# First pass of a fused token-mixer, delta-rule and expert kernel: the turns of the input moved two sequences ahead, into the last four groups of a sequence, and one wide part in each group

## The chip, the cores and the metric

The kernel runs on one NeuronCore of a Trainium2 chip. The metric is the device time of one execution in microseconds (us), the median of several runs. Engines are named as in the profile: PE is TensorE's matmul side and PEld its weight loads, DVE is VectorE, ACT is ScalarE, POOL is GpSimd, SP is the engine that issues the DMAs here.

## What is computed

The input is `x` (16 sequences, 512 rows, 256 x 4 values) and a text of 32 rows for each. A token projection contracts both last axes of `x`, and the text is put behind it, so each of the 16 sequences has 544 rows of 256 channels, `h`:

```python
h = einsum('bhid,oi,od->bho', x, weighted_sum, weight)
h = concatenate([h, txt], axis=1)
h = h + delta_rule_attention(layernorm(h), ...)
h = h + latent_attention_and_experts(layernorm(h), ...)
```

The delta rule is what matters here. It projects q, k and v, runs a causal convolution of 4 taps and SiLU over each, and then treats the sequence in chunks of 32 rows: in each tile of rows it inverts a triangular matrix for each of the 4 heads (`inv`), and it carries a state `S` from chunk to chunk:

```python
u_adj = u_i - w_i @ S
o_i = q_i @ S + attn @ u_adj
S = S + k_i.T @ u_adj
```

## The kernel before

All arithmetic is float32. There are three passes over the 16 sequences, with the results between them in DRAM: the first makes `h` and the delta rule's output, the second (long convolutions) and the third (gate, attention, experts) follow. The change touches only the first pass.

**Two kinds of work in the first pass.** For each sequence there is the *delta chain*: the inverse of each of five tiles (four of 128 rows, the last of 32) by repeated squaring, and 17 chunks of 32 rows. It is a chain: PE makes a product, ACT or DVE copies or combines it, PE makes the next. Its PE lines are 900 (products of keys), 907 and 927 (transposes), 917 (squares), 932 (product with R), 941 and 944 (u and w), 958, 965, 970 and 975 (the chunks). The other kind is the *front*, which needs no result of the chain. Its parts, in order: `turn` k = 0 to 8 (PE transposes `x`, lines 829 and 834, through banks 0 and 1; ACT copies each to `xT`, line 1413), `project` (16 matmuls of 128x512, line 840), `mean` (PE line 847, DVE 1785, ACT square 1424), `squares` (PE 853, ACT root 1427), four `recip` pieces (DVE 1795 and a product), twelve `qkv` pieces (PE 860, each with half a convolution on DVE, line 1814, and a SiLU on ACT, line 1442, after each second one), `beta` (PE 867, ACT sigmoid 1445), `bturn` (PE 873), `short` (six DVE pieces). `turned` parts (PE 885) transpose the sequence's own q, k, v and short convolution for the chain.

**How they are woven.** `delta_groups` (line 101) cuts the chain of one sequence into 42 groups, 0 to 41: groups 0 to 7 invert tile 0, groups 8 to 39 hold one piece of a chunk each and the inverse of the next tile, and groups 40 and 41 are the one chunk of the 32-row tile. The 32-row tile is inverted in groups 32 to 39, so its matmuls are small. `placed` (line 121) writes by hand which front part goes into which group, for PE, ACT and DVE each. `schedule` (line 175) makes the order of one sequence's body from it: in each group first the chain's parts, then the front's. Each engine works through its list in order. Parts placed with 1 belong to the next sequence, parts placed with 0 to the own one. Before the first body the front of sequence 0 runs alone (line 988 on PE, 1538 on ACT, 1912 on DVE), and the body of the last sequence has no front.

In the kernel before, the nine turns stand in groups 0 to 3 (two, two, two, three), the sixteen `project` matmuls in groups 4 to 12 (two in a group, one in two of them), `mean` in 14, `squares` in 17, `recip` on DVE in 18 to 21, `qkv` in 21 to 32, `beta` in 33 and 34, `bturn` in 37. Groups 38 to 41 have no wide part.

**Waits around the parts.** Turn k waits for the copy of turn k - 2, and the first for the `betan` of the sequence before (PE), the end of its convolutions (ACT: `xT` and the convolution's `z` share memory) and the store of its `h` (ACT, last turn). `project` waits for all nine copies; `recip` for the root; `qkv` 0 for the first two `recip` pieces; line 965 waits for DVE's 1896, which waits for 958. On SP, the load of the `x` after next waits for the last turn of the next one, and behind it in SP's queue stand the eight `TZD` transfers and the stores of the body.

Of the kernel before, what the change touches and what calls it, by code (L numbers as in the profile page):

```python
# [26 lines left out]
CONV = 4  # L27
# [93 lines left out]
def placed():  # L121


    pe, act, dve = ([[] for _ in DELTA] for _ in range(3))

    def put(engine, n, *part):
        engine[n].append(part)

    for n, (t, what) in ((0, (0, "s")), (1, (1, "k")), (2, (1, "q")), (3, (1, "v")), (4, (1, "s")), (5, (2, "s")),
# [3 lines left out]
        own = int(n >= 28)  # L133
        put(pe, n, own, "turned", t, what)
        put(act, n, own, "turned", t, what)
        if what == "q":
            put(dve, n + 1, own, "turned", t, what)
            put(act, n + 2, own, "root", t)
            put(dve, n + 3, own, "root", t)
    for k in range(9):  # L140
        put(pe, min(k // 2, 3), 1, "turn", k)
        put(act, min(k // 2, 3), 1, "turn", k)
    for n in range(2 * 8):
        put(pe, 4 + n * 9 // 16, 1, "project", n // 8, n % 8)
        put(act, 4 + n * 9 // 16, 1, "project", n // 8, n % 8)
    put(pe, 14, 1, "mean")
    put(dve, 15, 1, "mean")
    put(act, 16, 1, "mean")
    put(pe, 17, 1, "squares")
    put(act, 17, 1, "squares")  # L150
    for k in range(4):
        put(dve, 18 + k, 1, "recip", k)
    put(act, 21, 1, "recip", 3)
    for n in range(6):
        for a in range(2):
            put(pe, 21 + 2 * n + a, 1, "qkv", n, a)
            put(act, 21 + 2 * n + a, 1, "qkv", n, a)
            for j in (2 * a, 2 * a + 1):
                put(dve, 23 + 2 * n + a, 1, "conv", n, j)
        put(act, 25 + 2 * n, 1, "conv", n, CONV - 1)  # L160
    for a in range(2):
        put(pe, 33 + a, 1, "beta", a)
    put(act, 36, 1, "beta", 1)
    put(pe, 37, 1, "bturn")
    put(act, 37, 1, "bturn")
    for n in range(2 * FIRS[0]):
        put(dve, 35 + n, 1, "short", n // 2, n % 2)
    return pe, act, dve


PLACED = placed()
FRONT = [[part[1:] for group in engine for part in group if part[0]] for engine in PLACED]


def schedule(engine, front):

    order = []
    for n, group in enumerate(DELTA):
        order += [("delta",) + part for part in group]
        order += [part for part in PLACED[engine][n] if front or not part[0]]  # L180
    return order


# [65 lines left out]
def build(nc, x, txt, consts, tokw, tokws, wqn, wlat, weights, out, nseq=B):  # L249
    ctx = ExitStack()  # L250
    with ctx:
# [8 lines left out]
        def signal(name, per, start=0):  # L260
            return Signal(ctx.enter_context(nc.semaphore(name)), per, start, stage[0])
# [205 lines left out]
        xT_ps = signal("xT_ps", 9)  # L467
# [142 lines left out]

        block = ctx.enter_context(nc.Block())
        nloads = len(WEIGHTS) + 5
        ON_PE, ON_ACT_A, ON_DVE = (schedule(engine, True) for engine in range(3))
        LAST_PE, LAST_ACT, LAST_DVE = (schedule(engine, False) for engine in range(3))

        def turned_at(t, what):

# [15 lines left out]
        def _(sp):  # L633
# [10 lines left out]
            def load_x(i):  # L644
                sp.dma_start(xs.rearrange("p t i d -> p t (i d)"),
                             x[i].rearrange("(t p) i d -> p t (i d)", p=P)).then_inc(x_in.sem, 16)
                sp.dma_start(xt, txt[i]).then_inc(x_in.sem, 16)

            def store_h(i):
                sp.wait_ge(*tok_out(i, KB))  # L650
                sp.wait_ge(*xT_done(i, 9))
                sp.dma_start(hD[i], hx.rearrange("p b l -> p (b l)")).then_inc(h_out.sem, 16)
                sp.wait_ge(*a_norm(i, 2))
                sp.dma_start(hnD[i], hna.rearrange("p b l -> p (b l)")).then_inc(hn_out.sem, 16)
# [27 lines left out]
                             zeros[0:VROWS - WIN - L]).then_inc(pad_out.sem, 16)  # L682
            for b in range(KB):
                sp.dma_start(WRD[P * b:P * b + P], wr[:, b, :, :]).then_inc(wr_out.sem, 16)
            store_h(0)
            sp.wait_ge(wr_out.sem, 16 * KB)
            sp.wait_ge(*xT_ps(0, 9))
            load_x(1)
            for i in range(nseq):
                if i + 2 < nseq:  # L690
                    sp.wait_ge(*xT_ps(i + 1, 9))
# [100 lines left out]
        def _(pe):  # L792
# [187 lines left out]
            def body(i, order):  # L980

                for what, *k in order:
                    if what == "delta":
                        delta(i, *k)
                    else:
                        front(i + what, *k)

            for part in FRONT[0]:
                front(0, *part)
            for i in range(nseq - 1):  # L990
                body(i, ON_PE)
            body(nseq - 1, LAST_PE)


            for half in range(2):
                pe.wait_ge(v_in.sem, 16 * 2 * nseq * (half + 1))
                for g, (c0, c1) in enumerate(groups):
                    n = half * ngroup + g
# [387 lines left out]
        def _(act):  # L1386
# [136 lines left out]
            def prepare_a(function):  # L1523
                A(scrap[:, 15:16], K["eps5"], function)

            def body(i, order):

                act.wait_ge(*S_done(i, 0))
                act.wait_ge(*o_ps(i, 0))
                A(Sb[:, 0], Sb[:, 0], ACT.Copy, scale=0.0).then_inc(S_done.sem, 1)  # L1530
                for what, *k in order:
                    if what == "delta":
                        delta(i, *k)
                    else:
                        front(i + what, *k)

            prepare_a(ACT.Sqrt)
            for part in FRONT[1]:
                front(0, *part)
            for i in range(nseq - 1):  # L1540
                body(i, ON_ACT_A)
            body(nseq - 1, LAST_ACT)


            def window(half, g):
# [183 lines left out]
        def _(dve):  # L1729
# [174 lines left out]
            def body(i, order):  # L1904

                for what, *k in order:
                    if what == "delta":
                        delta(i, *k)
                    else:
                        front(i + what, *k)  # L1910

            for part in FRONT[2]:
                front(0, *part)
            for i in range(nseq - 1):
                body(i, ON_DVE)
            body(nseq - 1, LAST_DVE)


            def window(half, g):
# [304 lines left out]
            for t in range(T):  # L2224
                n = NT[t]
# [237 lines left out]
```

## Time and profile before

| what | value |
|---|---|
| median of 3 runs | 6242.94 us (6242.37 to 6245.31) |
| the profiled execution's own time | 6240.29 us |
| its span in the trace | 6238.2 us |
| PE busy | 5428.3 us, 87% of the span |
| PEld busy | 4216.5 us, 68% |
| DVE busy | 3498.9 us, 56% |
| ACT busy | 2422.7 us, 39% |
| POOL busy | 1326.8 us, 21% |
| mean granted clock of TensorE | 0.911 |

The profile is that of one execution. Matmuls are pipelined and their ends are modelled, so one that starts back to back with the next overlaps it slightly in the rows; the distance from start to start is the better measure. An idle time in brackets is that of the engine just before the row's instructions, with the work that ended it. The clock column is the share of full clock (2.4 GHz) that TensorE was granted: 0.50 is 1.2 GHz. The first pass ends at about 2320 us.

### The profile page before, as it was taken

What the parts mean: (1) busy time and instruction counts of PE and PEld (TensorE: products, weight loads), DVE (VectorE), ACT (ScalarE), POOL (GpSimd) and SP (SyncE); (2) the same over time, 40 slices, a digit from 0 to 9 for tenths busy, and PEclk for the clock granted to TensorE, in tenths of its full rate; (3) what the DMA queues carried; (4) which work ended last, traced back from release to release, by engine and by line L of the source; (5) the groups of instructions that cost most, each with busy time, mean ns of one, the idle gap of its engine ahead of it and who ended that gap; (6) DMA issues with size and microseconds to landing.
All of it is one profiled execution on the core that took longest, in us unless ns stands there. A gap on an engine that the chain in (4) does not pass through costs nothing.

```text
span 6238.2 us, 95058 instructions
## 1 busy us (share of the span) xinstructions
PE 5428.3 (87%) x37976; PEld 4216.5 (68%) x37976; DVE 3498.9 (56%) x6361; ACT 2422.7 (39%) x6323; POOL 1326.8 (21%) x1031
## 2 busy tenths in 40 slices
PE   3999999999999974459899889989988998998898
PEld 2777777777777763346667667666766766676676
DVE  4444555444455530256675666667566666756664
ACT  2555555555555530123432432343243234324323
POOL 0000000000000000033442442343244234324423
PEclk7999999899999976679999999999999999999999
DMA  3111111111111037400000000000000000000000
GB/s 111 59 47 43 61 43 43 43 61 49 43 61 43 29 84 201 109 22 26 12 22 29 17 14 29 26 12 22 29 16 15 29 26 12 22 29 15 16 29 5
DMA packets 225638, 250.45 MB, mean 40 GB/s; under 512 B 77840, under 2 KB 195856, under 8 KB 222512
## 3 DMA queue, kind: packets, MB, share of 16 engines
q1 hardware_dynamic: 225200, 244.37, 12.5%
q8 instruction: 304, 4.98, 0.3%
q14 instruction: 134, 1.10, 0.1%
HBM read 162.15 MB, written 98.96 MB: 42 GB/s over the span
## 4 chain that ended last, share of the span: by engine, by line
PE 73%; DVE 14%; ACT 7%; SPq 3%; issue 2%; POOL 1%; DMA 1%; POOLq 0%; DVEq 0%; ACTq 0%
PE PS L1292 7%; PE PS L932 4%; PE PS L1355 4%; PE PS L1127 4%; PE PS L917 4%; PE PS L1210 4%; PE PS L840 3%; DVE arena L2061 3%; PE PS L1221 3%; PE PS L965 3%; PE PS L860 3%; PE PS L1164 2%; PE PS L1057 2%; ACT arena L1616 2%; PE PS L1009 2%
## 5 line engine op out<-in xcount | busy, mean ns | idle before, releaser
L1616 ACT ACTIVATE arena<-PS,arena 128x256 f32<-128x256 f32 (+4 forms) x1088 | 573.3, 543 | 390.8 <-DVE arena L2061 384.9
L2319 POOL TENSOR_SCALAR arena<-arena 128x100 f32<-128x100 f32 x17 | 8.2, 485 | 2654.9 <-DVE arena L2234 2652.4
L1889 DVE TENSOR_TENSOR arena<-arena,PS 128x512 f32<-128x512 f32 (+1 forms) x320 | 193.8, 606 | 530.7 <-PE PS L932 529.5
L1127 PE MATMUL PS<-arena 64*128 64x256 f32 (+3 forms) x2048 | 391.3, 491 | 100.3 <-ACT arena L1616 77.3
L1210 PEld LDWEIGHTS PS<-cst,arena 128*128 128x128 f32 (+1 forms) x2880 | 324.6, 145 | 191.7 <-issue 116.1
L1210 PE MATMUL PS<-cst,arena 128*128 128x128 f32 (+1 forms) x2880 | 400.5, 289 | 60.1 <-ACT arena L1616 31.7
L2061 DVE TENSOR_REDUCE arena<-PS 128x2 f32<-128x1024 f32 (+4 forms) x416 | 443.3, 1066 | 14.3
L1695 ACT ACTIVATE arena<-PS 128x272 f32<-128x272 f32 x288 | 114.5, 397 | 723.8 <-PE PS L1292 723.8
L2087 DVE COPY arena<-PS 128x512 f32<-128x512 f32 (+1 forms) x544 | 347.5, 682 | 37.2 <-PE PS L1210 35.5
L1355 PE MATMUL PS<-arena,w_wd 128*128 128x272 f32 x1152 | 332.2, 415 | 0.5 <-DVE arena L2179 0.5
L1292 PE MATMUL PS<-arena,w_wg 128*128 128x272 f32 x1152 | 324.2, 405 | 0.0
L932 PE MATMUL PS<-arena 128*128 128x128 f32 (+1 forms) x2560 | 309.8, 265 | 12.2 <-ACT arena L1494 12.2
L917 PE MATMUL PS<-arena 128*128 128x128 f32 (+1 forms) x2560 | 306.6, 264 | 8.9 <-ACT arena L1490 8.9
L1292 PE MATMUL PS<-arena,w_wu 128*128 128x272 f32 x1152 | 312.8, 394 | 0.0
L932 PEld LDWEIGHTS PS<-arena 128*128 128x128 f32 (+1 forms) x2560 | 276.4, 179 | 42.3 <-ACT arena L1494 24.9
L917 PEld LDWEIGHTS PS<-arena 128*128 128x128 f32 (+1 forms) x2560 | 278.0, 178 | 34.6 <-issue 26.5
L2303 POOL TENSOR_TENSOR arena<-arena 128x640 f32<-128x640 f32 (+9 forms) x400 | 294.1, 735 | 31.3
L1127 PEld LDWEIGHTS PS<-arena 64*128 64x128 f32 x2048 | 165.8, 201 | 183.1 <-ACT arena L1616 106.0
L2323 POOL TENSOR_TENSOR arena<-arena 128x100 f32<-128x100 f32 x17 | 278.0, 16353 | 2.8 <-POOL arena L2320 0.4
L1292 PEld LDWEIGHTS PS<-arena,w_wg 128*128 128x128 f32 x1152 | 227.4, 199 | 56.1 <-issue 7.0
L2054 DVE TENSOR_TENSOR PS<-PS,cst 128x256 f32<-128x256 f32 (+2 forms) x352 | 192.9, 548 | 128.7 <-PE PS L1127 128.1
L1164 PE MATMUL PS<-arena,w_wq 128*128 128x272 f32 x1024 | 259.6, 399 | 2.8 <-ACT arena L1631 2.8
(269 smaller groups left out, 11728.9 us busy)
## 6 DMA issues: line engine op xcount, KB each, us to landing
arena<-FT SPq DMA_DIRECT2D x17, 2560.0 KB, 9.2
arena<-x SPq DMA_DIRECT2D x16, 2048.0 KB, 7.7
FT<-arena SPq DMA_DIRECT2D x48, 512.0 KB, 3.0
TZD<-WRD SPq DMA_DIRECT2D x128, 128.0 KB, 4.9
arena<-TZD SPq DMA_DIRECT2D x16, 1024.0 KB, 4.8
FT<-arena SPq DMA_DIRECT2D x64, 256.0 KB, 3.5
arena<-VD SPq DMA_DIRECT2D x32, 320.0 KB, 5.2
arena<-hnD SPq DMA_DIRECT2D x17, 544.0 KB, 3.6
```

Of the source, the lines that this page charges most:

```text
L917: last = mm(PS[0:n, 4, P * hh:P * hh + n], XT[0:n, hh, 0:n], X[0:n, hh, 0:n], start=True, stop=True)
L932: last = mm(PS[0:n, 6, P * hh:P * hh + n], X[0:n, hh, 0:n], R[0:n, hh, 0:n], start=True, stop=True)
L1127: last = mm(PS[:, 2 * (n % 2) + e, w * r:w * r + w], qT[rows, m, tok(t)], kz[rows, 0:w], start=True, stop=True)
L1164: last = mm(PS[:, query_bank(m) + a, 0:HALF], wq[:, b, P * QORDER[m]:P * QORDER[m] + P], x1[:, b, cols(a)], start=b == 0, stop=b == KB - 1)
L1210: last = tr(PS[0:NT[k] if t == 4 else P, bank, P * s:P * s + P], src, ident)
L1292: last = mm(PS[:, bank, 0:HALF], w[:, e, b, :], xn[:, b, cols(a)], start=b == 0, stop=b == KB - 1)
L1355: last = mm(PS[:, 6 + m, 0:HALF], wd[:, e, P * m:P * m + P], gu[:, (n - 1) % 2, :], start=e == MOE[0], stop=e == MOE[-1])
L1616: last = A(dst, src, ACT.Exp, bias=nmax[:, t % 2, at:at + 1], accum_out=rsum[:, t % 2, at:at + 1])
L2061: RED(dst, row, AX.X, ALU.max, negate=True).then_inc(max_done.sem, 1)
L2087: CP(prT[0:n_k, q % 6, :], PS[0:n_k, TURN[q % 3], :]).then_inc(pT_v.sem, 1)
L2303: TT(q3[:, :, 0:w], q3[:, :, 0:w], q3[:, :, w:2 * w], ALU.add).then_inc(st_level.sem, 1)
L2323: TT(st4[:, :, 1, :], ms.rearrange("p (g h) -> p g h", h=GH), powers[:, 0:1].to_broadcast([P, 100]).rearrange("p (g h) -> p g h", h=GH), A ...
```

## The change

The nine turns leave groups 0 to 3 and go to groups 38 to 41 (two, two, two, three), now for the sequence two ahead. The sixteen `project` matmuls go to groups 0 to 12: two in groups 0, 4 and 8, one in each other. `mean`, `squares`, `recip`, `qkv`, the convolutions, `beta` and `short` each move one group earlier; `bturn` stays in 37. The front of sequence 0 before the first body is followed by the turns of sequence 1. The last body has no front, the one before it has no turns. On SP the load of sequence 1's `x` goes ahead of the stores of sequence 0's `h`.

```diff
--- before.py
+++ after.py
@@ -121,6 +121,7 @@
 def placed():
 
 
+
     pe, act, dve = ([[] for _ in DELTA] for _ in range(3))
 
     def put(engine, n, *part):
@@ -137,47 +138,51 @@
             put(dve, n + 1, own, "turned", t, what)
             put(act, n + 2, own, "root", t)
             put(dve, n + 3, own, "root", t)
-    for k in range(9):
-        put(pe, min(k // 2, 3), 1, "turn", k)
-        put(act, min(k // 2, 3), 1, "turn", k)
     for n in range(2 * 8):
-        put(pe, 4 + n * 9 // 16, 1, "project", n // 8, n % 8)
-        put(act, 4 + n * 9 // 16, 1, "project", n // 8, n % 8)
-    put(pe, 14, 1, "mean")
-    put(dve, 15, 1, "mean")
-    put(act, 16, 1, "mean")
-    put(pe, 17, 1, "squares")
-    put(act, 17, 1, "squares")
+        put(pe, n * 13 // 16, 1, "project", n // 8, n % 8)
+        put(act, n * 13 // 16, 1, "project", n // 8, n % 8)
+    put(pe, 13, 1, "mean")
+    put(dve, 14, 1, "mean")
+    put(act, 15, 1, "mean")
+    put(pe, 16, 1, "squares")
+    put(act, 16, 1, "squares")
     for k in range(4):
-        put(dve, 18 + k, 1, "recip", k)
-    put(act, 21, 1, "recip", 3)
+        put(dve, 17 + k, 1, "recip", k)
+    put(act, 20, 1, "recip", 3)
     for n in range(6):
         for a in range(2):
-            put(pe, 21 + 2 * n + a, 1, "qkv", n, a)
-            put(act, 21 + 2 * n + a, 1, "qkv", n, a)
+            put(pe, 20 + 2 * n + a, 1, "qkv", n, a)
+            put(act, 20 + 2 * n + a, 1, "qkv", n, a)
             for j in (2 * a, 2 * a + 1):
-                put(dve, 23 + 2 * n + a, 1, "conv", n, j)
-        put(act, 25 + 2 * n, 1, "conv", n, CONV - 1)
+                put(dve, 22 + 2 * n + a, 1, "conv", n, j)
+        put(act, 24 + 2 * n, 1, "conv", n, CONV - 1)
     for a in range(2):
-        put(pe, 33 + a, 1, "beta", a)
-    put(act, 36, 1, "beta", 1)
+        put(pe, 32 + a, 1, "beta", a)
+    put(act, 35, 1, "beta", 1)
     put(pe, 37, 1, "bturn")
     put(act, 37, 1, "bturn")
+    for k in range(9):
+        put(pe, 38 + min(k // 2, 3), 2, "turn", k)
+        put(act, 38 + min(k // 2, 3), 2, "turn", k)
     for n in range(2 * FIRS[0]):
-        put(dve, 35 + n, 1, "short", n // 2, n % 2)
+        put(dve, 34 + n, 1, "short", n // 2, n % 2)
     return pe, act, dve
 
 
 PLACED = placed()
-FRONT = [[part[1:] for group in engine for part in group if part[0]] for engine in PLACED]
-
-
-def schedule(engine, front):
+
+
+def front_parts(engine, ahead):
+    return [part[1:] for group in PLACED[engine] for part in group if part[0] == ahead]
+
+
+def schedule(engine, ahead):
+
 
     order = []
     for n, group in enumerate(DELTA):
         order += [("delta",) + part for part in group]
-        order += [part for part in PLACED[engine][n] if front or not part[0]]
+        order += [part for part in PLACED[engine][n] if part[0] <= ahead]
     return order
 
 
@@ -610,8 +615,7 @@
 
         block = ctx.enter_context(nc.Block())
         nloads = len(WEIGHTS) + 5
-        ON_PE, ON_ACT_A, ON_DVE = (schedule(engine, True) for engine in range(3))
-        LAST_PE, LAST_ACT, LAST_DVE = (schedule(engine, False) for engine in range(3))
+        ORDER = [[schedule(engine, ahead) for ahead in range(3)] for engine in range(3)]
 
         def turned_at(t, what):
 
@@ -682,10 +686,10 @@
                              zeros[0:VROWS - WIN - L]).then_inc(pad_out.sem, 16)
             for b in range(KB):
                 sp.dma_start(WRD[P * b:P * b + P], wr[:, b, :, :]).then_inc(wr_out.sem, 16)
+            sp.wait_ge(*xT_ps(0, 9))
+            load_x(1)
             store_h(0)
             sp.wait_ge(wr_out.sem, 16 * KB)
-            sp.wait_ge(*xT_ps(0, 9))
-            load_x(1)
             for i in range(nseq):
                 if i + 2 < nseq:
                     sp.wait_ge(*xT_ps(i + 1, 9))
@@ -985,11 +989,11 @@
                     else:
                         front(i + what, *k)
 
-            for part in FRONT[0]:
-                front(0, *part)
-            for i in range(nseq - 1):
-                body(i, ON_PE)
-            body(nseq - 1, LAST_PE)
+            for q, ahead in ((0, 2), (0, 1), (1, 2)):
+                for part in front_parts(0, ahead):
+                    front(q, *part)
+            for i in range(nseq):
+                body(i, ORDER[0][min(2, nseq - 1 - i)])
 
 
             for half in range(2):
@@ -1535,11 +1539,11 @@
                         front(i + what, *k)
 
             prepare_a(ACT.Sqrt)
-            for part in FRONT[1]:
-                front(0, *part)
-            for i in range(nseq - 1):
-                body(i, ON_ACT_A)
-            body(nseq - 1, LAST_ACT)
+            for q, ahead in ((0, 2), (0, 1), (1, 2)):
+                for part in front_parts(1, ahead):
+                    front(q, *part)
+            for i in range(nseq):
+                body(i, ORDER[1][min(2, nseq - 1 - i)])
 
 
             def window(half, g):
@@ -1909,11 +1913,11 @@
                     else:
                         front(i + what, *k)
 
-            for part in FRONT[2]:
-                front(0, *part)
-            for i in range(nseq - 1):
-                body(i, ON_DVE)
-            body(nseq - 1, LAST_DVE)
+            for q, ahead in ((0, 2), (0, 1), (1, 2)):
+                for part in front_parts(2, ahead):
+                    front(q, *part)
+            for i in range(nseq):
+                body(i, ORDER[2][min(2, nseq - 1 - i)])
 
 
             def window(half, g):
```

## Rows read from the trace of the kernel before

**Rows 1.** The page, 40 slices of the span: granted clock of TensorE, tenths.
```profile
PEclk7999999899999976679999999999999999999999
```

**Rows 2.** Stretches: start:end length, busy us of each engine, PEclk, DMA share, GB/s.
```profile
972.49:1044.39 71.90, 67.90 (x450) 55.30 (x449) 29.92 (x73) 35.84 (x85) 0.00 (x0) 0.96 0.26 82
1044.39:1080.21 35.82, 35.56 (x262) 31.80 (x262) 23.43 (x44) 21.48 (x51) 0.00 (x0) 1.00 0.05 21
1080.21:1095.23 15.02, 13.27 (x126) 10.16 (x125) 11.40 (x27) 9.49 (x26) 0.00 (x0) 0.86 0.01 2
1095.23:1108.68 13.45, 12.38 (x66) 10.33 (x65) 4.12 (x10) 4.63 (x14) 0.00 (x0) 0.50 0.00 0
...
1091.00:1115.00 24.00, 22.35 (x122) 18.62 (x120) 8.68 (x23) 11.04 (x29) 0.00 (x0) 0.50 0.08 24
...
2212.00:2299.00 87.00, 72.04 (x597) 63.47 (x596) 34.01 (x90) 42.12 (x108) 0.00 (x0) 1.00 0.25 68
```

**Rows 3.** PE in order of time, end of one sequence and start of the next.
```profile
1104.01 1.03 PE L958 MATMUL PS<-arena 128*32 128x128 f32 x4 [0.56 <-issue]
1105.55 1.22 PE L965 MATMUL PS<-arena 128*128 128x128 f32 x4 [0.50 <-DVE arena L1896]
...
1108.68 2.08 PE L900 MATMUL PS<-arena 64*128 64x256 f32 x8
...
1111.17 1.92 PE L829 MATMUL PS<-cst,arena 128*128 128x128 f32 x8
1112.87 1.06 PE L907 MATMUL PS<-cst,arena 128*128 128x128 f32 x4
...
1114.15 1.46 PE L829 MATMUL PS<-cst,arena 128*128 128x128 f32 x8
1115.45 1.06 PE L917 MATMUL PS<-arena 128*128 128x128 f32 x8
...
1116.56 1.13 PE L829 MATMUL PS<-cst,arena 128*128 128x128 f32 x8
...
1121.64 0.28 PE L834 MATMUL PS<-cst,arena 32*128 32x32 f32 x2 [0.36 <-ACT arena L1413]
...
2065.40 2.08 PE L900 MATMUL PS<-arena 64*128 64x256 f32 x8
```

**Rows 4.** PE in order of time, waits in the middle of a sequence.
```profile
1021.73 1.16 PE L932 MATMUL PS<-arena 128*128 128x128 f32 x8 [0.58 <-ACT arena L1494]
...
1032.02 0.66 PE L907 MATMUL PS<-cst,arena 128*128 128x128 f32 x4 [1.18 <-DVE arena L1865]
...
1044.39 0.66 PE L927 MATMUL PS<-cst,arena 128*128 128x128 f32 x4 [0.69 <-ACT arena L1494]
...
1047.12 1.08 PE L860 MATMUL PS<-arena,w_wqkv 128*128 128x272 f32 x4
```

**Rows 5.** PE in order of time in the last sequence, which has no front parts.
```profile
2219.37 1.16 PE L932 MATMUL PS<-arena 128*128 128x128 f32 x8 [0.47 <-ACT arena L1494]
...
2221.31 1.10 PE L941 MATMUL PS<-arena 128*128 128x64 f32 x8 [0.56 <-DVE arena L1889]
...
2251.43 1.06 PE L917 MATMUL PS<-arena 128*128 128x128 f32 x8
...
2253.28 0.66 PE L927 MATMUL PS<-cst,arena 128*128 128x128 f32 x4
```

**Rows 6.** DVE in order of time, same sequence as rows 4.
```profile
1029.57 1.35 DVE L1785 TENSOR_TENSOR arena<-arena,PS 128x544 f32<-128x544 f32 x2
...
1037.36 1.00 DVE L1795 RECIPROCAL arena<-arena 128x136 f32<-128x136 f32 x1
...
1086.43 1.61 DVE L1814 SCALAR_TENSOR_TENSOR arena<-arena,w_convw 128x544 f32<-128x544 f32 x2
```

**Rows 7.** PE in order of time, the first sequence's front and the first body.
```profile
90.33 6.64 PE L829 MATMUL PS<-cst,arena 128*128 128x128 f32 x32 [53.43 <-DVE gk L1775]
...
156.26 0.66 PE L885 MATMUL PS<-cst,arena 128*128 128x128 f32 x2 [2.13 <-DVE arena L1829]
```

## The prediction

> **What bounds the kernel now.** I read the clock line of the page first. Its first 15 slices, the first pass, are 7 to 9 where a steady full clock would read 9 throughout [rows 1]: something lowers TensorE's clock again and again. Then I laid stretches over one sequence of this pass (they are the same in every sequence): its head, groups 0 to 20, its middle, groups 21 to 31, the approach to the end, groups 32 to 37, and groups 38 to 41. They take 71.90, 35.82, 15.02 and 13.45 us, 136.19 in all, with PE busy 67.90, 35.56, 13.27 and 12.38 [rows 2]. So PE is the bound, with some 7 us of waits in each sequence, and DVE and ACT are busy half the time. The reader should see the clock beside it: full in the middle, 0.50 throughout groups 38 to 41, and 0.50 from 1091 to 1115, which is 24 us of each sequence [rows 2]. It falls where the small matmuls of the 32-row tile stand with waits between them, and it comes back some 6 us into the next sequence. In the half-clock stretch one pair of turns takes 1.70 us from start to start (1111.17 to 1112.87), at full clock 1.0 [rows 3]. Over eight sequences, from 972.49 to 2065.40, the mean period is 136.61 [rows 2, 3], so an extra 0.4 a sequence is lost in single disturbances.
>
> The last sequence has no front and shows the chain's own pace. There PE idles 15 of 87 us and the clock is still 1.00 [rows 2, 5].
>
> **The change, part by part.** All terms are for one of the 14 bodies that get everything (0 to 13).
>
> *Head, groups 0 to 20: 71.9 before.*
> - The turns leave. Start to start they take 1.70, 1.30, about 1.0, and for the last three with their wait for ACT 1.5 [rows 3]: -5.5.
> - If the clock is full again by the start of the sequence, the other work at its front loses what half clock cost: line 900 from 2.0 to 1.1, the two transposes of 885 and line 907 about 0.9 together [rows 3]: -1.8.
> - One `qkv` piece moves in from group 21: +0.9 [rows 4].
> - Waits filled or removed: `mean` now fills the 0.58 ahead of line 932; the 1.18 ahead of line 907 goes, as DVE's subtraction of the mean (1.35 us, ahead of line 1865 in its queue) moves a group forward and `squares` stands there; a `qkv` piece fills the 0.69 ahead of 927 [rows 4, 6]; a smaller wait behind the 1.18 goes too, 0.3: -2.8.
> - Waits opened. In groups 0 to 5 the chain's steps leave room for about one wide part each: a square takes 1.85 us from its start to the next transpose (2251.43 to 2253.28) [rows 5], of which PE has 0.9 of its own, and a `project` piece covers the rest; I cost spreading them at nothing. Groups 14, 17 and 18 now hold no wide part: 932 to 941 takes 1.94 [rows 5] against 1.35 of work, so 0.6; for the other two 0.8. Group 7 has one piece instead of two: 0.15. And the first `recip` piece now stands on DVE in group 17, behind the scaling of keys and ahead of line 1896, which line 965 waits for. It takes 1.00 and its product 0.44 [rows 6], and line 965 comes 1.0 late by my count, bounded by 0 (if DVE had a gap there) and 1.45: +2.5.
> - Sum: -6.7, so the head takes about 65.2.
>
> *Middle:* the same parts a group later in the chain's order, nothing.
>
> *Approach, groups 32 to 37:* group 34 loses its `beta` piece, but DVE's last convolution pair (1.61 [rows 6]) now stands ahead of line 1896 of group 34, and 965 waits for that. PE finds nothing to gain: +0.2, between -0.9 (the moved piece's whole length) and +1. The sigmoid comes a group earlier and no longer holds `bturn`; that saving is inside the bound.
>
> *Groups 38 to 41: 13.45 before.* Three pairs of turns at half clock, 1.7 each, and the last three at full clock, 1.5: +6.6. They fill the waits of 0.56 and 0.50 [rows 3]: -1.1. Turns are the first work here that keeps PE busy without a pause, and I expect the clock back about when group 41 begins, which halves that group's own 3.3 us: -1.7. Sum +3.8. ACT's nine copies stand behind the chain's copies in the same groups; PE works 3 to 8 us between pairs, which covers them.
>
> So a full body changes by -6.7 + 0.2 + 3.8 = -2.7 us. Fourteen of them: -38. The single disturbances (the gap ahead of 907 is the widest in the middle) should go: 0.4 x 14 = -6. Body 14 gets the new head without the turns behind it: -6.7. Ahead of the first body stand nine more turns: sequence 0 needed 6.64 for eight of them [rows 7], with the ninth and ACT's table load ahead of its copies I take 8.7, less the 2.13 that line 885 waited for DVE and that they cover [rows 7]: +6.6.
>
> SP's queue: sequence 1's load goes ahead of two stores that wait for later events, and in each body the load, the eight `TZD` transfers and the stores behind them are released earlier, never later; `x` then has nearly a whole sequence to land. Nothing.
>
> **Sum.** -38 - 6 - 6.7 + 6.6 = -44. Against the profiled execution's own 6240.3 that is 6196; the median stands 2.7 above that execution, so -44 on it gives 6199. I say 6200. Passes two and three are untouched.
>
> **Rivals.**
> 1. *The head's gain is eaten (chance 0.20).* For: three `recip` pieces follow the first at shorter distances than before, each 1.44 of DVE [rows 6], and one more delay like the first in groups 19 to 20, together with 1.5 behind the convolutions in groups 32 to 35 (the bound above), makes 2.5 a body. Against: DVE is busy only 30 of 72 us in the head [rows 2]. 14 x 2.5 = 35: **6235**.
> 2. *The clock comes back after the first pairs, or does not fall (0.10).* For: the pair in group 38 follows `bturn` and a chunk piece almost without pause. Against: groups 34 to 37 become thinner than they were, and lines 941 and 944 of the 32-row tile still part the first pair from the second. If it is back by group 39, 7.1 us of chain work there halves nearly, and two pairs cost 0.7 less each: about 5.2 a body, 73: **6127**.
> 3. *The clock does not come back on turns (0.10), slower.* The mechanism: the turns now stand where the clock is low, and it rises only behind the first products with new data, in the next sequence. Decisive is whether it is full when line 900 starts. If not, group 41 stays at half (+1.7, and +0.5 for the turns), line 900 and two `project` pieces take 5.9 instead of 3.0, and group 1 1.0 more: 6.1 a body, 14 x 6.1 = 85: **6285**, slower than before. Against it: the clock came back at 1115, and from 1111.17 to there PE did only transposes, turns, 907 and 885 [rows 3]. The Trainium skill, "TensorE: Matmul & The Clock Gate", section "Part 4: PE-mode transpose", says that transposes do not count as TensorE activity the way matmuls do, and so do not bring the full clock; by it this rival would be the forecast. The trace here does not agree, so I leave it 0.10.
> 4. Between 1 and 2, the clock back one or two us sooner or later than I put it, 6165 to 6180 or 6215 to 6225 (0.10).
>
> **How the numbers follow.** My forecast has 0.50, own range 6180 to 6218. The range of 6145 to 6242 leaves out rivals 2 and 3, together 0.2. A measurement of this kernel can tell 0.2%, 12.5 us, from no change, so "same" is 6230.5 to 6255.5. Faster: 0.50 + 0.10 + 0.10 and a third of rival 1, 0.77. Same: the rest of rival 1, 0.13. Slower: rival 3, 0.10.
>
> **What the profile of the changed kernel would show.** The distance between two sequences' line 900 near 133.5 instead of 136.6 (rival 1: 136, rival 2: 128, rival 3: 142). A half-clock stretch of about 20 us in each sequence instead of 24, ending before line 900, whose eight matmuls then take 1.1 and not 2.1. No wait ahead of 907 in group 16, but one of about 1 us ahead of 965 in group 19, ended by DVE's line 1896, behind line 1795. Groups 0 to 20 in about 65 us, and groups 38 to 41 in about 17. Line 829 in pairs between 958, 975 and 965 with no wait for ACT except at the last turn. I am wrong if line 900 is still at half clock, or if the head is not shorter by more than the turns' own 5.5 us.

## The result and the profile after

The changed kernel takes 6147.83 us, the median of 4 runs (6146.02 to 6151.89), beside 6242.65 for the kernel before: a ratio of 0.985 with an interval of 0.9838 to 0.9861, or 95 us less. I had forecast 43 less, 6200, with 6145 as the low end. The time is just inside the range, and the gain is over twice the one forecast.

The page of the profile after, its span, PE's busy time and the clock by slice:

```profile
span 6147.8 us, 95088 instructions
...
PE 5371.2 (87%) x37976; PEld 4172.8 (68%) x37976; DVE 3503.7 (57%) x6361; ACT 2415.1 (39%) x6323; POOL 1325.0 (22%) x1031
...
PEclk7999998999999987589999999999999999999999
```

PE's busy time is 57 us less than before (5428.3) with the same 37976 instructions: nothing was removed, they ran faster. The clock line hardly differs from [rows 1], since a slice is longer than a sequence and averages the stretches away. The cause has to be read in shorter stretches.

The same four sections of a sequence as in [rows 2], for two sequences of the changed kernel, with the stretch at half clock of each (columns as there):

```profile
940.86:1004.53 63.67, 61.53 (x420) 49.55 (x419) 31.13 (x74) 31.68 (x79) 0.00 (x0) 1.00 0.30 94
1004.53:1040.78 36.25, 35.76 (x263) 31.93 (x262) 23.34 (x44) 21.51 (x52) 0.00 (x0) 1.00 0.04 16
1040.78:1056.62 15.84, 13.79 (x122) 10.50 (x122) 10.94 (x27) 9.19 (x25) 0.00 (x0) 0.74 0.01 2
1056.62:1073.53 16.91, 16.62 (x100) 14.70 (x99) 3.86 (x10) 8.69 (x22) 0.00 (x0) 0.64 0.02 6
1048.40:1068.90 20.50, 19.41 (x121) 16.58 (x119) 6.59 (x16) 11.02 (x28) 0.00 (x0) 0.50 0.01 2
...
1173.46:1189.30 15.84, 13.79 (x122) 10.51 (x122) 10.93 (x27) 9.19 (x25) 0.00 (x0) 0.75 0.01 1
1189.30:1201.82 12.52, 12.22 (x100) 10.97 (x99) 3.79 (x10) 8.47 (x22) 0.00 (x0) 0.90 0.03 9
1181.50:1191.70 10.20, 9.48 (x71) 7.78 (x72) 4.20 (x10) 6.52 (x17) 0.00 (x0) 0.50 0.01 2
```

The head (groups 0 to 20) takes 63.67 instead of 71.90, with 61.53 of PE work in it, all at full clock. The middle is 36.25, the approach 15.84. In the last four groups the two sequences part: the first takes 16.91 with 20.5 us at half clock around it, the second 12.52 with 10.2. Before, every sequence had 24 us at half clock, or 27 with a disturbance.

The end of that second sequence on PE, in order of time (lines are 4 higher than before: 833 is the turn, 877 `bturn`, 904 the next sequence's first product):

```profile
1180.05 0.71 PE L969 MATMUL PS<-arena 128*128 128x128 f32 x4 [0.96 <-DVE arena L1900]
...
1182.21 0.37 PE L931 MATMUL PS<-cst,arena 32*32 32x32 f32 x4 [1.09 <-ACT arena L1498]
...
1188.04 1.33 PE L877 MATMUL PS<-cst,arena 128*128 128x128 f32 x5
1189.30 0.63 PE L936 MATMUL PS<-arena 32*32 32x32 f32 x8
1189.86 1.22 PE L962 MATMUL PS<-arena 128*128 128x128 f32 x4
1190.88 1.50 PE L833 MATMUL PS<-cst,arena 128*128 128x128 f32 x8
1192.31 0.63 PE L945 MATMUL PS<-arena 32*32 32x64 f32 x8
...
1195.70 1.16 PE L833 MATMUL PS<-cst,arena 128*128 128x128 f32 x8
...
1201.61 0.28 PE L838 MATMUL PS<-cst,arena 32*128 32x32 f32 x2 [0.29 <-ACT arena L1417]
1201.82 1.13 PE L904 MATMUL PS<-arena 64*128 64x256 f32 x8
```

Line 962 takes 1.22 us at 1189.86, where its like, line 969, took 0.71 at 1180.05: half clock. The pair on line 833 still starts in it and takes 1.50. When the pair is done, the 32-row pieces behind it already run at full clock: line 945 is 0.63 here, and the next pair 1.16. The reader should see that the clock came back during the first pair, in group 38, and not in group 41, and that line 904 is 1.13 and not 2.08 as in [rows 3].

To put numbers on all sequences I took the start of each section in each of the first 14 sequences of both profiles (start of line 900 or 904, of the third line 927 or 931 behind group 16's, of group 32's 900 or 904, and of the fourth 932 or 936 behind that) and averaged:

```text
us, mean of sequences 0 to 13      before   after   difference   forecast
head, groups 0 to 20                72.03    63.67      -8.36    -6.7, and -0.4 for disturbances
middle, groups 21 to 31             35.83    36.25      +0.42     0
approach, groups 32 to 37           15.37    15.93      +0.56    +0.2
last four, groups 38 to 41          13.44    14.15      +0.71    +3.8
sequence                           136.67   130.00      -6.66    -3.1
of it at half clock                 24.76    14.14     -10.6
```

14 x 6.66 is 93 us. Sequence 14 gives 6.6, the nine turns ahead of the first body cost 7.0 (its first product starts at 159.00 instead of 152.05). That is 93 us at the start of the last sequence, and 2.6 are lost again behind it. That leaves some 90 us between the two profiled executions; between the medians it is 95.

### The profile page after: what moved, and what is told of

It reads as the page before. It is cut to its first block, busy times and chain, and to the rows that moved or that the text cites. A ratio compares the mean times of both kernels' runs of the same rounds, so it can differ in the third digit from the quotient of the medians.

```text
span 6147.8 us, 95088 instructions
## 1 busy us (share of the span) xinstructions
PE 5371.2 (87%) x37976; PEld 4172.8 (68%) x37976; DVE 3503.7 (57%) x6361; ACT 2415.1 (39%) x6323; POOL 1325.0 (22%) x1031
## 3 DMA queue, kind: packets, MB, share of 16 engines
q1 hardware_dynamic: 225200, 244.37, 12.7%
## 4 chain that ended last, share of the span: by engine, by line
PE 71%; DVE 15%; ACT 7%; SPq 3%; issue 2%; POOL 1%; DMA 1%; DVEq 0%; POOLq 0%; ACTq 0%
PE PS L1296 8%; PE PS L1359 4%; PE PS L936 4%; PE PS L1131 4%; PE PS L921 4%; PE PS L1214 4%; PE PS L844 3%; DVE arena L2065 3%; PE PS L1225 3%; PE PS L1168 2%; PE PS L1061 2%; ACT arena L1620 2%; PE PS L969 2%; PE PS L864 2%; PE PS L1013 2%
```

## Experiments

Two theories. The *clock theory*: the moved turns bring TensorE's full clock back soon behind `bturn`, and the gain over my sum is PE work done at full clock. Its rival, the *filling theory*: the turns and the spread wide parts fill waits, and the clock is incidental. The means below are over the first 14 sequences of each profile, as in the table above.

**Turns alone.** Edit of the changed kernel: all other parts back to their groups of before.

```diff
-        put(pe, n * 13 // 16, 1, "project", n // 8, n % 8)
+        put(pe, 4 + n * 9 // 16, 1, "project", n // 8, n % 8)
```

(the same on ACT; `mean` to `short` each one group later again)

> Only the turns move (groups 38 to 41, two sequences ahead); project, mean, squares, recip, qkv, beta and short stay where they were before the change. Clock theory (the turns' place behind bturn brings the full clock back early, and that is where most of the gain beyond the sum came from): the end section, groups 38 to 41, as in the changed kernel, about 14 us on average with half-clock stretches of 10 to 20 us, and the head about 68 instead of 72; about 134 us from sequence to sequence, total 6190 to 6210. Rival (the spreading of the wide parts makes the gain): the end section is 17 us or more, total 6225 or above.

Measured: 6203.97 us, ratio 0.9941 (0.9924 to 0.9957). Head and last four groups of one of its sequences:

```profile
960.61:1028.29 67.68, 61.77 (x417) 48.94 (x415) 29.50 (x72) 31.84 (x78) 0.00 (x0) 1.00 0.28 86
1079.23:1096.14 16.91, 16.62 (x99) 14.69 (x98) 4.56 (x11) 8.69 (x22) 0.00 (x0) 0.64 0.02 6
```

The head is 68.04 on average, the last four groups 14.34, half-clock time 12.7 a sequence. So the turns alone bring the clock back, and they are worth 38 of the 95 us. In the head PE now waits 5.9 of 67.68 us, against 4.0 before and 2.1 in the changed kernel: where the turns left, waits opened.

**The rest alone.** Edit: the turns in groups 0 to 3 again and `project` in 4 to 12.

```diff
-        put(pe, 38 + min(k // 2, 3), 2, "turn", k)
+        put(pe, min(k // 2, 3), 1, "turn", k)
-        put(pe, n * 13 // 16, 1, "project", n // 8, n % 8)
+        put(pe, 4 + n * 9 // 16, 1, "project", n // 8, n % 8)
```

(the same on ACT)

> The turns stay in groups 0 to 3 of the sequence before, project in groups 4 to 12; mean to short stand one group earlier as in the changed kernel. Clock theory: the half-clock stretch stays 24 us and the end section 13.45 us; the head wins about 2.8 us of waits and loses nearly as much to new ones, so the total is 6235 to 6255. Rival (the earlier mean and squares and the removed wait ahead of the square are worth much): 6215 or below.

Measured: 6240.5 us, ratio 0.9998 (0.9988 to 1.0007). Head, last four groups and the half-clock stretch of a sequence:

```profile
970.30:1041.29 70.99, 68.48 (x453) 55.84 (x453) 31.46 (x75) 35.81 (x86) 0.00 (x0) 0.96 0.27 85
1093.39:1106.84 13.45, 12.39 (x66) 10.32 (x65) 3.42 (x9) 4.63 (x14) 0.00 (x0) 0.50 0.00 0
1084.80:1112.10 27.30, 25.34 (x152) 20.68 (x151) 9.54 (x25) 11.99 (x32) 0.00 (x0) 0.50 0.07 22
```

The head is 0.9 shorter on average, the middle and the approach are 0.9 longer together. The half-clock stretch is even longer, 27.3 us in each of the 14 sequences. The earlier places are worth nothing by themselves. Since 38 and 1 don't add up to 95, the rest of the gain needs both: only when the turns are gone can `project` be spread over groups 0 to 12.

**The spreading.** Edit of the changed kernel: `project` at `n * 9 // 16`, two a group in groups 0 to 8, none in 9 to 12.

> The changed kernel with the project matmuls at two a group in groups 0 to 8 and none in 9 to 12. It measures the spreading: groups 11 and 12 open waits of about 0.9 us each and 9 and 10 smaller ones, the first groups are full anyway, so the head takes 1.5 to 2.5 us more and the total is 6170 to 6185. Rival (spreading is worth nothing, the head is bound by PE's work): 6145 to 6152.

Measured: 6186.31 us, ratio 0.9915 (0.99 to 0.9929). The head of one sequence:

```profile
955.57:1021.60 66.03, 62.64 (x421) 49.77 (x420) 31.05 (x74) 31.58 (x79) 0.00 (x0) 1.00 0.29 90
```

It is 66.0 in every sequence, 2.35 more than with one wide part a group, of which PE is busy with 1.1. At the start of the last sequence this kernel is 42 us behind the changed one, and 14 x 2.35, or 33, of them are the head; the last four groups, at 14.82 on average, give 9. The median is 38 above the changed kernel's, and 1 above the range expected.

**The turns a group later.** Edit: three each in groups 39, 40 and 41, none in 38.

```diff
-        put(pe, 38 + min(k // 2, 3), 2, "turn", k)
+        put(pe, 39 + k // 3, 2, "turn", k)
```

(the same on ACT)

> The changed kernel with the turns in groups 39, 40 and 41 (three each) and none in 38. Clock theory: no dense stretch forms behind bturn in group 38, so the clock comes back only behind the turns of groups 39 and 40; half-clock stretches of 20 us or more in every sequence, end section about 17 us instead of 14.2, total about 6185 (6175 to 6200). Rival (the turns fill waits, the clock is incidental): end section within 0.5 us of the changed kernel's, total 6145 to 6158.

Measured: 6186.96 us, ratio 0.991 (0.9896 to 0.9925). Last four groups and half-clock stretch of a sequence:

```profile
1071.22:1088.35 17.13, 16.58 (x99) 14.38 (x99) 3.86 (x10) 8.81 (x22) 0.00 (x0) 0.67 0.02 6
1062.20:1082.70 20.50, 19.61 (x126) 16.39 (x124) 7.18 (x18) 10.78 (x28) 0.00 (x0) 0.50 0.00 1
```

Head and middle are those of the changed kernel to 0.01 us. The last four groups take 16.87 on average against 14.15, with 17 to 20.5 us at half clock in every sequence. This is the case that my prediction had summed (17), and it gives 39 us of the 52 by which I was off. The filling theory falls here. The same work stands in the same section, and the idle times in it grew by one of 0.26 us, for ACT's copy, 4 us over 14 sequences. The rest is PE's own time: it is busy for 16.58 of the 17.13 us here, and for 12.22 of 12.52 in the second sequence shown for the changed kernel.

**Three turns first.** Edit: three in group 38, two in each of the others.

```diff
-        put(pe, 38 + min(k // 2, 3), 2, "turn", k)
+        put(pe, 38 + max(0, (k - 1) // 2), 2, "turn", k)
```

(the same on ACT)

> The changed kernel with three turns in group 38 and two each in 39, 40 and 41. Clock theory: the dense stretch behind bturn is longer, so the clock is back by group 39 in nearly every sequence: half-clock stretches of 10 to 14 us in all, end section 13.0 to 13.5 us, total about 6137 (6130 to 6143). Rival: no difference that can be measured, 6145 to 6152, or slower, as turn 2 waits in group 38 for ACT's copy of turn 0.

Measured: 6158.42 us, ratio 0.9865 (0.985 to 0.988), 10.6 us slower than the changed kernel and outside what the clock theory expected. Three stretches in order of time, from the approach on, and a row of PE from the second of them:

```profile
1311.20:1321.40 10.20, 9.76 (x73) 8.06 (x74) 4.49 (x10) 6.53 (x17) 0.00 (x0) 0.50 0.00 0
1321.40:1324.80 3.40, 3.01 (x26) 2.57 (x25) 0.38 (x1) 2.06 (x6) 0.00 (x0) 1.00 0.02 5
1324.80:1328.20 3.40, 3.40 (x19) 3.40 (x19) 0.22 (x1) 1.06 (x5) 0.00 (x0) 0.50 0.00 0
```

```profile
1322.27 0.75 PE L833 MATMUL PS<-cst,arena 128*128 128x128 f32 x4 [0.39 <-ACT arena L1417]
```

The clock came back as expected, but from the fifth sequence on it fell again soon behind in every second one, for 3.4 us, and in those between it stayed low for 20.5. The last four groups take 15.20 on average, against 14.15. The wait for ACT's copy, which the rival named, is there in five of the 14 sequences, 0.39 to 0.40 us each, but the one of 0.29 ahead of the last turn is gone in all of them, so waits did not make this kernel slower; half-clock time did, 16.3 a sequence against 14.1. So an early return isn't all: the clock can be lost again behind it. Why the sequences alternate was not tested.

**`bturn` and the turns a group earlier.** Edit: `bturn` in 36 on both engines, turn k in group 37 + k // 2.

> The changed kernel with bturn in group 36 and the turns in groups 37 to 41 (two, two, two, two, one). Clock theory: the dense stretch begins a group earlier, so the half-clock stretch shortens by one or two steps to about 7 to 10 us in every sequence, total 6120 to 6140. Rival: the turns in 37 wait for ACT (sigmoid, table load ahead of the copies), the stretch begins no earlier and a wait of over 1 us opens in group 38: total 6148 to 6165.

Measured: 6131.09 us, ratio 0.9823 (0.9801 to 0.9845), over a wide spread of 6113.82 to 6144.22. The approach, the last four groups and the half-clock stretch of one sequence:

```profile
1164.38:1182.03 17.65, 15.54 (x131) 12.22 (x130) 10.93 (x27) 11.46 (x30) 0.00 (x0) 0.74 0.00 1
1182.03:1193.88 11.85, 11.85 (x92) 10.47 (x91) 3.51 (x10) 6.51 (x17) 0.00 (x0) 0.81 0.01 2
1172.80:1186.40 13.60, 13.21 (x91) 11.00 (x91) 4.87 (x10) 8.97 (x21) 0.00 (x0) 0.50 0.01 2
```

The time is in the forecast band, the reason isn't: the mean half-clock time is 14.4 us and not 7 to 10, and the two sections together take 29.8 instead of 30.1. The wait of over 1 us that the rival expected in group 38 is not there either. The profiled execution took 6144.22, the longest of the four, so the sections stand for the slow end of the spread. I count it as no support.

**Useless transposes in place of turns.** This is the test that separates work from place. Edit of the kernel *before*: nothing is moved, and PE gets 8 extra transposes in each of groups 38 to 41, whose result nobody reads.

```diff
+                elif what == "dummy":
+                    pe.wait_ge(*betan_done(s, 1))
+                    for _ in range(8):
+                        tr(PS[:, 0, 0:P], wqkv[:, 0, 0:P], ident)
...
+    for n in range(38, 42):
+        put(pe, n, 1, "dummy")
```

> The kernel before, nothing moved, with eight useless transposes of 128x128 added on PE in each of the groups 38 to 41 (into bank 0, as many as two turns have). Clock theory: the useless work brings the full clock back before the next sequence, so the head loses what half clock cost there (2 us) and its single disturbances, while the end section grows from 13.45 to about 14 to 15 us (its own chain work goes faster, the added work costs 3.4 to 5); total between 6205 and 6245, that is, 3.4 to 6.8 us more PE work in each sequence costs nothing or less than nothing. Rival (only the place of the work counts, waits are filled): 4 x 0.86 to 1.7 us less 1.1 of filled waits is added to each sequence, total 6275 to 6320.

Measured: 6195.06 us, ratio 0.9926 (0.9908 to 0.9943): the kernel with 32 transposes *more* in each sequence is 49 us faster, 10 below even the clock theory's band. Head, last four groups and half-clock stretch, and below them PE in order of time (line 875 is the useless work):

```profile
953.21:1022.52 69.31, 65.31 (x450) 53.06 (x449) 29.49 (x72) 35.20 (x84) 0.00 (x0) 1.00 0.27 85
...
1074.31:1086.26 11.95, 11.95 (x97) 10.48 (x96) 4.46 (x11) 5.05 (x15) 0.00 (x0) 0.85 0.00 0
1067.50:1077.70 10.20, 9.59 (x65) 7.69 (x63) 4.59 (x10) 6.35 (x16) 0.00 (x0) 0.50 0.01 2
```

```profile
1075.87 1.91 PE L875 MATMUL PS<-cst,w_wqkv 128*128 128x128 f32 x8
1077.72 0.64 PE L947 MATMUL PS<-arena 32*32 32x64 f32 x8
...
1081.13 1.04 PE L875 MATMUL PS<-cst,w_wqkv 128*128 128x128 f32 x8
...
1086.26 1.14 PE L906 MATMUL PS<-arena 64*128 64x256 f32 x8
```

The half-clock stretch is 10.2 us in each of the 14 sequences. The first eight transposes take 1.91, as at half clock, and the 32-row piece behind them 0.64, as at full. The last four groups take 12.03 on average against 13.44 before, with 32 transposes added. The head takes 69.31 against 72.03, though nothing in it was touched: against the sequence of [rows 2] it is 2.59 shorter with the same 450 PE instructions, and PE's busy time in it is 2.59 less.

**Work where the clock falls.** Edit of the changed kernel: useless work at the ends of groups 34 and 35, shortly ahead of the waits of lines 969 (0.96) and 931 (1.09) in the rows above, once as products and once as transposes.

```diff
+    for g, count in ((34, 8), (35, 12)):
+        put(pe, g, 1, "fill", count)
...
+                elif what == "fill":
+                    pe.wait_ge(*turned_out(s, turned_at(0, "k")))
+                    for _ in range(k[0]):
+                        tr(PS[:, 2, 0:P], wqkv[:, 0, 0:P], ident)
```

(with products: counts 2 and 3, `mm` over 256 columns)

> The changed kernel with useless products added on PE, two of 128x256 in group 34 and three in group 35, into a free bank, where PE waits 0.96 and 1.09 us. Clock theory: PE is kept busy where the clock falls, so it falls later or not at all; without a fall the approach takes about 15 us and the end section 10.5 to 11, 4 us less a sequence, total 6090 to 6110. Rival (the clock falls for the thin 32-row work itself, whatever stands beside it): clock and total as in the changed kernel or up to 10 us slower, 6148 to 6160.

> As with the products, but transposes of 128x128 are added, eight in group 34 and twelve in group 35, of nearly the same PE time. If transposes hold the clock as products do: within 10 us of the run with products, 6090 to 6115. Rival (transposes do not count as activity for the clock, as the Trainium skill's page TensorE: Matmul & The Clock Gate says in Part 4: PE-mode transpose): the clock falls as in the changed kernel or earlier, total 6148 to 6165.

Measured: products 6113.79 us, ratio 0.9793 (0.9773 to 0.9814); transposes 6102.66 us, ratio 0.9782 (0.9763 to 0.9801). They beat the changed kernel by 34 and 45 us. The products' median is 4 above the range expected, and the two lie 11 apart where at most 10 was expected. A whole sequence, its approach and its last four groups with the transposes, then PE in order of time:

```profile
915.08:1040.87 125.79, 121.81 (x921) 101.99 (x919) 69.20 (x153) 70.75 (x177) 0.00 (x0) 1.00 0.16 53
...
1015.00:1029.42 14.42, 13.38 (x142) 10.57 (x142) 10.94 (x27) 9.34 (x27) 0.00 (x0) 1.00 0.01 2
1029.42:1040.87 11.45, 11.15 (x98) 9.93 (x98) 3.79 (x10) 8.23 (x20) 0.00 (x0) 1.00 0.03 9
```

```profile
1019.89 1.04 PE L879 MATMUL PS<-cst,w_wqkv 128*128 128x128 f32 x8
...
1022.60 1.53 PE L879 MATMUL PS<-cst,w_wqkv 128*128 128x128 f32 x12
...
1029.76 0.71 PE L968 MATMUL PS<-arena 128*128 128x128 f32 x4
```

Both waits are gone, and the clock does not fall at all: 125.79 us, all at 1.00. The approach takes 14.42, the last four groups 11.45, and the head and middle are as they were. Of the 14 sequences 8 are like this one with transposes and 5 with products; in the others the clock fell for 3.4 to 13.7 us near group 38.

A third piece of useless transposes, four in group 37 ahead of `bturn`:

> The changed kernel with useless transposes in groups 34 (eight), 35 (twelve) and, ahead of bturn behind the wait for the sigmoid, 37 (four). With eight and twelve alone the clock still fell for 3.4 us in every third sequence, at the start of group 38. Clock theory: with the four it does not fall in any of the first 14 sequences, 125.8 to 126.2 us each, total 6088 to 6100. Rival: the four only add their own 0.43 us a sequence, 6103 to 6110.

Measured: 6103.64 us, ratio 0.9767 (0.9749 to 0.9784), nothing more. The clock still fell in 6 of 14 sequences, as many as without the four, so this expectation of the clock theory was a miss, and the four only moved the place.

**The changed kernel again.**

> The changed kernel itself beside the others on one chip. Its time depends on where its sequences fall against the steps in which the clock changes, so half-clock stretches of 10, 14 and 20 us are mixed as before, 6140 to 6156. Rival (the mixture was an accident of one chip): another mean of the end section by more than 0.7 us, more than 10 us in total.

Measured: 6147.95 us, ratio 0.9843 (0.9828 to 0.9859), with the last four groups at 14.45 on average and half-clock stretches of 10.2 to 23.9 us, mixed in another order.

## Why the prediction was wrong in size

1. *What bounds the kernel.* Right: PE, with a clock that falls where the 32-row tile stands and comes back in the next sequence. In every run the chain's own work is the same; what changed is where other PE work stands, its waits and the clock.
2. *Head.* Forecast 65.2, measured 63.67. The turns' own time and the half clock at its front went as summed: groups 0 to 12 gained 7.6 us in the first of the sequences above against [rows 2], where the sum had 7.15; 0.2 of the difference is the last three turns with their wait, which took 1.70 from start to start (1120.15 to 1121.85) and not 1.5. In groups 13 to 20 I had new waits too large. The late line 965 is there, as named (969 now), but 0.53 and not 1.0:

```profile
985.43 1.10 PE L945 MATMUL PS<-arena 128*128 128x64 f32 x8 [0.34 <-DVE arena L1893]
...
993.10 0.60 PE L911 MATMUL PS<-cst,arena 128*128 128x128 f32 x4
...
994.55 1.16 PE L921 MATMUL PS<-arena 128*128 128x128 f32 x8 [0.41 <-ACT arena L1494]
...
998.48 0.71 PE L969 MATMUL PS<-arena 128*128 128x128 f32 x4 [0.53 <-DVE arena L1900]
```

   Their reason is in DVE's order, the reciprocal and its product ahead of line 1900 (1896 before):

```profile
996.54 0.98 DVE L1799 RECIPROCAL arena<-arena 128x136 f32<-128x136 f32 x1
997.56 0.44 DVE L1802 TENSOR_TENSOR arena<-arena 128x272 f32<-128x272 f32 x1
998.01 0.41 DVE L1900 TENSOR_TENSOR arena<-arena,PS 32x256 f32<-32x256 f32 x1
```

   And line 907 (911 now) has no wait any more. With the disturbances the head was off by 1.3 a sequence, 18 us in all.
3. *Middle and approach.* Forecast +0.2, measured +1.0. In the approach line 969 waits 0.96 for DVE as said, but the clock also falls 2.1 us earlier in the sequence's work (7.9 instead of 10.0 behind group 32's start, on average). That is 11 us the other way. Both come from the parts that moved a group earlier and not from the turns: with the turns alone moved the middle takes 35.82 and the clock falls at 10.0, with the rest alone 36.26 and 7.3.
4. *Last four groups: the step that failed.* "I expect the clock back about when group 41 begins", a term of +3.8. In 10 of the 14 sequences the half-clock stretch was only 10.2 or 13.7 us and the clock was back about when group 39 began, so the term was +0.7: 3.1 us x 14 = 43 of the 52 us. I had counted the small pieces of group 39 against an earlier return. Where the turns stand a group later, that judgement holds and the time is 6187. Rival 2, to which I gave 0.10, is what happened in these ten, only at 3.9 us each (16.87 with the turns a group later, 12.99 on average in these ten) and not 5.2; its own terms, half of 7.1 and twice 0.7, add up to 4.95.
5. *Ahead of the first body.* Forecast 8.7 and 2.1 back, measured 7.0 and 2.1 back. The turns took 7.9 with their wait for ACT, and the front ahead of them ended 1 us sooner.
6. *Rival 3* was out by the transposes. Useless transposes brought the clock back (10.2 us at half clock instead of 24.8) and kept it up as well as products did (6103 and 6114). The Trainium skill, "TensorE: Matmul & The Clock Gate", section "Part 4: PE-mode transpose", says that a transpose doesn't count as TensorE activity in the same way, and that the full clock doesn't engage for it; this case's runs disagree. The 142 that the prediction names for rival 3's distance between sequences should have read 140.

One decision, where the clock returns, carried most of the error. I had set it once for all 14 sequences, with the other outcome as a rival; in fact both outcomes are mixed from sequence to sequence, and the time lies between the two that I gave, 6200 and 6127.

**What stays open.** Why the clock returns behind the first pair in some sequences and only 8 to 11 us later in others with the same instructions. The experiments show that the place of the work decides how often. The two profiles of the changed kernel, 28 sequences, also show what the outcomes go with, namely how long ahead of group 38's first product the clock fell:

```text
fell ahead of group 38     half-clock stretch     sequences
6.1 to 8.0 us              10.2                   13
8.1 to 9.0 us              20.5 or 23.9            9
9.2 to 9.4 us              13.7                    6
```

The three ranges don't overlap, and the place of the fall moves from one sequence to the next. Why it moves, and why the borders lie there, no run shows; nor is the alternation in the run with three turns first explained.

## What to carry to other kernels

Read the granted clock by section before summing waits. In a stretch of small dependent matmuls the question about movable TensorE work is not only which wait it fills but whether it stands where the clock is about to fall or could return: 32 useless transposes, some 5 us of PE time, made a sequence 3.6 us shorter. Work that depends on nothing (here the input's transposes, fetched two sequences ahead) is the right material for it. And moving one part alone showed a gain of 38, the other 1, together 95: parts of a reordering that make room for each other have to be tried together.

## What was not expected of the hardware

Useless work made a TensorE-bound kernel faster: 32 extra transposes a sequence took 6244 us to 6195, and 20 in two waits took 6148 to 6103. A 128-row piece of four matmuls took 1.22 us at half clock and 0.71 at full in the same program. By an estimate from these rows the clock was worth more than all waits: the 22.35 us of PE work in the half-clock stretch of [rows 2] would take some 9 us less at full clock (0.71 for 1.22), and all waits of that sequence together are 7.
